# K and V of batches 1 to 3 as five F32R products over 128 rows, with Q and K split by Pool

**Profile.** How to read it: one execution, slowest core, us unless ns; L and a number is a source line. 1 busy time by engine, 2 the same in 40 slices (tenths; PEclk the granted TensorE clock), 3 DMA queues, 4 the chain that set the end, 5 groups by cost and what they waited for, 6 DMA issues and landing times. The chain is left out here.

```text
span 1111.2 us, 14834 instructions
## 1 busy us (share of the span) xinstructions
PE 1072.6 (97%) x5510; PEld 520.5 (47%) x5510; DVE 657.9 (59%) x909; ACT 574.2 (52%) x1065; POOL 141.3 (13%) x156
## 2 busy tenths in 40 slices
PE   5889999999999999999999999998999999999998
PEld 2443435344434433433534443334566666666665
DVE  3988776886677798577598578420562222222226
ACT  2147776776667777577687667762211111111111
POOL 4013000003000003000000040020002333333210
PEclk9989999999999999999999999998999999999999
DMA  6451120320202302202022020110851111111125
GB/s 164 102 142 35 25 60 1 103 60 1 59 12 49 93 16 57 60 1 60 1 59 61 1 59 2 58 57 1 296 180 35 48 48 43 43 48 48 38 71 177
DMA packets 37495, 68.74 MB, mean 62 GB/s; under 512 B 6385, under 2 KB 22770, under 8 KB 37426
## 3 DMA queue, kind: packets, MB, share of 16 engines
q1 hardware_dynamic: 30352, 55.19, 19.0%
q0 software_dynamic: 3744, 10.23, 3.0%
q10 hardware_dynamic: 3330, 2.38, 0.8%
HBM read 32.34 MB, written 9.31 MB: 37 GB/s over the span
## 5 line engine op out<-in xcount | busy, mean ns | idle before, releaser
L570 ACT ACTIVATE probs<-ring_ps 128x512 f32<-128x512 f32 (+1 forms) x832 | 443.0, 597 | 138.9 <-PE ring_ps L720 134.1
L835 DVE TENSOR_REDUCE mpart<-s_ps 128x2 f32<-128x1024 f32 x384 | 457.9, 1220 | 94.8 <-PE s_ps L707 94.7
L720 PE MATMUL ring_ps<-qst,kst 64*128 64x512 f32 (+1 forms) x832 | 233.3, 465 | 4.0 <-ACT probs L570 3.3
L735 PE MATMUL pv_ps<-probs,vp 128*32 128x512 f32 (+2 forms) x1664 | 222.3, 607 | 0.7 <-ACT probs L570 0.7
L720 PEld LDWEIGHTS ring_ps<-qst,kst 64*128 64x128 f32 (+1 forms) x832 | 100.4, 181 | 218.4 <-ACT probs L570 110.9
L707 PE MATMUL s_ps<-kst,qst 63*128 63x512 f32 (+1 forms) x1024 | 182.3, 400 | 8.4 <-DVE mpart L835 6.9
L1056 ACT ACTIVATE s_sb<-gu_ps 128x512 f32<-128x512 f32 x55 | 32.9, 597 | 255.0 <-PE gu_ps L1147 255.0
L1147 PE MATMUL gu_ps<-wgu,xbT 128*128 x312 | 140.3, 592 | 0.0
L1314 DVE TENSOR_TENSOR h_sb<-s_sb,gu_ps 128x512 f32<-128x512 f32 x55 | 37.8, 687 | 168.6 <-ACT s_sb L1056 168.6
L707 PEld LDWEIGHTS s_ps<-kst,qst 63*128 63x128 f32 x1024 | 92.2, 186 | 81.0 <-DVE mpart L835 55.6
L1147 PEld LDWEIGHTS gu_ps<-wgu,xbT 128*128 128x128 f32 x312 | 59.3, 190 | 58.0 <-issue 56.0
(11 more groups left out here) (153 smaller groups left out, 705.0 us busy)
## 6 DMA issues: line engine op xcount, KB each, us to landing
kst<-parts SPq DMA_DIRECT2D x45, 401.0 KB, 5.4
qst<-parts SPq DMA_DIRECT2D x48, 128.0 KB, 4.5
wgu<-in_WgT SPq DMA_DIRECT2D x16, 256.0 KB, 8.4
wgu<-in_WuT SPq DMA_DIRECT2D x16, 256.0 KB, 8.4
wd<-in_WdT SPq DMA_DIRECT2D x8, 512.0 KB, 9.6
wgu<-picked SPq DMA_DIRECT2D x8, 512.0 KB, 7.6
cold<-in_ctxT SPq DMA_DIRECT2D x3, 800.5 KB, 4.1
x<-in_x SPq DMA_DIRECT2D x4, 512.0 KB, 6.6
```

Of the source, the lines that this page charges most:

```text
L570: nc.scalar.activation(probs[0:w, m % NPB, h, :], ring_ps[0:w, bank(("st", idx)), :], ACT.Exp, scale=SCALE).then_inc(exp_done, 1)
L720: nc.tensor.matmul(ring_ps[0:w, bank(("st", idx)), :], kst[u % NKB][rows, h // 2, mt * P:mt * P + w], qst[u % NKB][rows, h // 2, :], start ...
L735: last = nc.tensor.matmul(pv_ps[32 * h:32 * h + c1 - c0, :], values[:, c0:c1], probs[0:w, m % NPB, h, :], start=(mt == 0), stop=(mt == MT ...
L835: nc.vector.tensor_reduce(mpart[:, :, p, t, q], s_ps[:, n % NSP], AX.X, ALU.max).then_inc(s_free, 1)
```

**Starting point.**

| | before |
|---|---|
| median of 3 runs | 1112.49 us |
| the profiled execution, its time | 1112.9 us |
| the profiled execution, its span | 1111.2 us |
| TensorE busy (PE) | 1072.6 us, 97% |
| VectorE busy (DVE) | 657.9 us, 59% |
| ScalarE busy (ACT) | 574.2 us, 52% |
| Pool busy | 141.3 us, 13% |
| 340 to 375 us of the span: PE, DVE, ACT, Pool busy | 34.79, 22.46, 23.13, 0.00 us |
| granted TensorE clock, mean and in 340 to 375 us | 0.994 and 1.00 of full speed |
| K products (L639), 128 records | 53.0 us busy |
| V products (L604), 208 records | 53.8 us busy |

**Reference program.**

```python
# x: 4 x 512 x 256, ctx: 4 x 1601 x 192, 16 heads of 16
xn = layernorm(x)
q, k, v = xn @ Wq + bq, ctx @ Wk + bk, ctx @ Wv + bv
out = softmax(q @ k.T / 4) @ v            # per head
x = x + tanh(g_xattn) * (relu(out @ W1 + b1) @ W2 + b2)
# then: x = x + tanh(g_ffn) * (shared expert + top 2 of 8 experts of layernorm(x))
```

**Patch.** For batches 1 to 3 the weights and the context are split into F32R high and low parts by Pool (round, then subtract in place). The products of K and V are then five F32R ones over 128 rows: high by high, high by low, low by high for the first 128 rows of the context; for the other 64 rows the context is loaded twice, so that one tile holds the high parts over the low parts, and two products with doubled weights cover all of it. bv moves from the row of ones to ScalarE's copy of the attention's output. Q and K of these batches are emptied once by ScalarE in float32, and Pool makes the high and the low part from that in SBUF; VectorE has no part in it. The quarters of the keys become 402, 402, 400 and 400. Batch 0 goes as before, but for the zeros in the padding, the cuts and bv.

```diff
-KCH = MP // 4
+KCUT = (0, 402, 804, 1204, MP)
...
+    def on_act(job):
+        return job[0] in ("XT", "V", "OT", "W1") or (job[0] in ("Q", "K") and job[1] > 0)
...
-        QK_LOADS, W_LOADS = 5, 11
+        QK_LOADS, W_LOADS = 6, 12
...
-                for dst, r0, r1 in ((c0, 0, P), (c1, P, C)):
+                for dst, r0, r1 in ((c0, 0, P), (c1[0:C - P], P, C), (c1[C - P:P], P, C)):
...
-                sp.wait_ge(free_dve, max(freed["K", b, hg // 2, 3], freed["Q", b, hg // 2]))
+                if b == 0:
+                    sp.wait_ge(free_dve, max(freed["K", b, hg // 2, 3], freed["Q", b, hg // 2]))
+                else:
+                    sp.wait_ge(qk_lo, max(parts_at["K", b, hg // 2, 3], parts_at["Q", b, hg // 2]))
...
+            def round_to(hi, raw, done):
+                nc.gpsimd.tensor_scalar(hi, raw, 1.0, None, ALU.mult).then_inc(done, 1)
+            def rest_of(lo, raw, hi, done):
+                nc.gpsimd.tensor_tensor(lo, raw, hi.bitcast(F32), ALU.subtract).then_inc(done, 1)
...
+            def part_ctx(b, q):
+                cols = slice(KCUT[q], KCUT[q + 1])
+                pool.wait_ge(ctx_loaded, 64 + 96 * b)
+                round_to(c0_hi[:, cols], c0[:, cols], ctx_hi)
+                round_to(c1_both[:, cols], c1[:, cols], ctx_hi)
+                pool.wait_ge(ctx_hi, 8 * (b - 1) + 2 * (q + 1))
+                rest_of(c0_lo[:, cols], c0[:, cols], c0_hi[:, cols], ctx_lo)
+                pool.wait_ge(ctx_lo, 8 * (b - 1) + 2 * q + 1)
+                rest_of(c1_both[C - P:P, cols], c1[C - P:P, cols], c1_both[C - P:P, cols], ctx_lo)
+                pool.wait_ge(ctx_lo, 8 * (b - 1) + 2 * (q + 1))
+
+            def halve(job):
...
+                pool.wait_ge(free_act, freed[job])
+                nc.gpsimd.tensor_scalar(hi, lo.bitcast(F32), 1.0, None, ALU.mult).then_inc(qk_hi, 1)
+                pool.wait_ge(qk_hi, parts_at[job])
+                nc.gpsimd.tensor_tensor(lo, lo.bitcast(F32), hi.bitcast(F32), ALU.subtract).then_inc(qk_lo, 1)
...
                 b, hg = divmod(u, 4)
+                if hg == 1 and b + 1 < B:
+                    for q in range(4):
+                        part_ctx(b + 1, q)
+                    for job in parted:
+                        if job[1] == b + 1:
+                            halve(job)
...
+                        nc.scalar.activation(kc[:, dt, 1, cols].bitcast(F32), slot[:, 0:KCUT[q + 1] - KCUT[q]], ACT.Identity,
+                                             bias=bk[:, dt:dt + 1]).then_inc(free_act, 1)
...
-                for k, (c, wv) in enumerate(((c0, wv0), (c1, wv1))):
+                products = (((c0, wv0), (c1, wv1)) if b == 0 else
+                            ((c0_hi, wv0_hi), (c0_hi, wv0_lo), (c0_lo, wv0_hi),
+                             (c1_both, wv1_twice), (c1_both, wv1_lo)))
...
+                        pe.wait_ge(w_lo, 4)
+                        pe.wait_ge(ctx_lo, 8 * (b - 1) + 2 * (q + 1))
+                        products = ((wk0_hi, c0_hi), (wk0_lo, c0_hi), (wk0_hi, c0_lo),
+                                    (wk1_twice, c1_both), (wk1_lo, c1_both))
```

More of the change, by code:

```diff
@@ L188, in build @@
         parts = kept("parts", [P, 4 * (N + MP)])
+        with nc.sbuf_tensor("c0_lo", [P, MP], F32R) as c0_lo:
+            pass
         cold = kept("cold", [P, 2 * MP])
@@ L197, in build @@
         shared = (xn2, xn2T, wgu_s, wd_s, wr, rb, logit)
-        attention(nc, I, x1, stats, mv, veps, power, rstd, tg, ident, rows_dram, parts, cold, shared)
+        attention(nc, I, x1, stats, mv, veps, power, rstd, tg, ident, rows_dram, parts, cold, c0_lo, shared)
         experts(nc, I, O, x1, stats, mv, veps, power, rstd, tg, ident, rows_dram, picked_dram, shared)
@@ L220, in attention @@
 def attention(nc, I, x1, stats, mv, veps, power, rstd, tg, ident, rows_dram,
-              parts, cold, shared):
+              parts, cold, c0_lo, shared):
     xn2, xn2T, wgu_s, wd_s, wr, rb, logit = shared
@@ L247, in bank_owner @@
         return ring[n - NR] if n >= NR else None
-    by_act = [job for job in order if job[0] in ("XT", "V", "OT", "W1")]
-    by_dve = [job for job in order if job[0] not in ("XT", "V", "OT", "W1")]
-    leading = [job for job in order if job[0] in ("Q", "K")]
+    def on_act(job):
+        return job[0] in ("XT", "V", "OT", "W1") or (job[0] in ("Q", "K") and job[1] > 0)
+    by_act = [job for job in order if on_act(job)]
+    by_dve = [job for job in order if not on_act(job)]
+    leading = [job for job in order if job[0] in ("Q", "K") and job[1] == 0]
+    parted = [job for job in order if job[0] in ("Q", "K") and job[1] > 0]
+    parts_at = {job: n + 1 for n, job in enumerate(parted)}
     freed = {job: n + 1 for jobs in (by_act, by_dve) for n, job in enumerate(jobs)}
@@ L273, in attention @@
         wq = sb("wq", [P, 2, D])
-        wk0, wk1 = sb("wk0", [P, D]), sb("wk1", [P, D])
-        wv0, wv1 = sb("wv0", [P, D]), sb("wv1", [P, D])
+        with nc.sbuf_tensor("w_rest", [P, 4 * D], F32R) as w_rest:
+            wk0_lo, wv0_lo, wk1_lo, wv1_lo = (w_rest[:, i * D:(i + 1) * D] for i in range(4))
+        w_kv = sb("w_kv", [P, 4 * D])
+        wk0, wv0, wk1, wv1 = (w_kv[:, i * D:(i + 1) * D] for i in range(4))
         bq, bk, b1 = sb("bq", [P, 2]), sb("bk", [P, 2]), sb("b1", [P, F1 // P])
@@ L280, in attention @@
         c0, c1 = cold[:, 0:MP], cold[:, MP:2 * MP]
+        c0_hi, c1_both = sb("c0_hi", [P, MP], F32R), sb("c1_both", [P, MP], F32R)
+        wk0_hi, wv0_hi = sb("wk0_hi", [P, D], F32R), sb("wv0_hi", [P, D], F32R)
+        wk1_twice, wv1_twice = sb("wk1_twice", [P, D], F32R), sb("wv1_twice", [P, D], F32R)
+        bv = sb("bv", [P, 2])
         xn = sb("xn", [P, NT, D])
@@ L306, in attention @@
         half_loaded = sem("half_loaded")
+        ctx_hi, ctx_lo = sem("ctx_hi"), sem("ctx_lo")
+        w_hi, w_lo = sem("w_hi"), sem("w_lo")
         padded = sem("padded")
@@ L311, in attention @@
         hi_ready = sem("hi_ready")
+        qk_hi, qk_lo = sem("qk_hi"), sem("qk_lo")
         xn_ready = sem("xn_ready")
@@ L341, in load_ctx @@
             def load_ctx(b):
-                if b > 0:
-                    sp.wait_ge(job_full, count(("V", b - 1, VJOBS - 1)))
-                for dst, r0, r1 in ((c0, 0, P), (c1, P, C)):
-                    sp.dma_start(dst[0:r1 - r0, 0:M], I["ctxT"][b, r0:r1, :]).then_inc(ctx_loaded, 16)
-                    sp.dma_start(dst[0:r1 - r0, M:MP], I["ctxT"][b, r0:r1, 2 * M - MP:M]).then_inc(ctx_loaded, 16)
-            cut = 2 * KCH
+                sp.wait_ge(job_full, count(("V", b - 1, VJOBS - 1)))
+                for dst, r0, r1 in ((c0, 0, P), (c1[0:C - P], P, C), (c1[C - P:P], P, C)):
+                    sp.dma_start(dst[:, 0:M], I["ctxT"][b, r0:r1, :]).then_inc(ctx_loaded, 16)
+                    sp.dma_start(dst[:, M:MP], I["ctxT"][b, r0:r1, 2 * M - MP:M]).then_inc(ctx_loaded, 16)
+            cut = KCUT[2]
             sp.dma_start(c0[:, 0:cut], I["ctxT"][0, 0:P, 0:cut]).then_inc(ctx_begun, 16)
@@ L357, in load_first_stacks @@
             def load_first_stacks():
-                half = slice(0, 2 * KCH)
-                rest = slice(2 * KCH, MP)
+                half = slice(0, KCUT[2])
+                rest = slice(KCUT[2], MP)
                 sp.wait_ge(free_dve, freed["K", 0, 0, 1])
@@ L470, in _ @@
             add_bias(1)
+            def round_to(hi, raw, done):
+                nc.gpsimd.tensor_scalar(hi, raw, 1.0, None, ALU.mult).then_inc(done, 1)
+            def rest_of(lo, raw, hi, done):
+                nc.gpsimd.tensor_tensor(lo, raw, hi.bitcast(F32), ALU.subtract).then_inc(done, 1)
+            pool.wait_ge(job_full, count(("V", 0, VJOBS - 1)))
+            for raw, hi in ((wk0, wk0_hi), (wv0, wv0_hi), (wk1, wk1_twice), (wv1, wv1_twice)):
+                round_to(hi[:], raw, w_hi)
+            pool.wait_ge(w_hi, 4)
+            for raw, hi, lo in ((wk0, wk0_hi, wk0_lo), (wv0, wv0_hi, wv0_lo),
+                                (wk1, wk1_twice, wk1_lo), (wv1, wv1_twice, wv1_lo)):
+                rest_of(lo, raw, hi[:], w_lo)
+            def part_ctx(b, q):
[9 more added lines that the diff above has]
+            def halve(job):
+                if job[0] == "Q":
+                    hi, lo = qc[:, job[2], 0, :], qc[:, job[2], 1, :]
+                else:
+                    _, _, dt, q = job
+                    cols = slice(KCUT[q], KCUT[q + 1])
+                    hi, lo = kc[:, dt, 0, cols], kc[:, dt, 1, cols]
+                pool.wait_ge(free_act, freed[job])
+                nc.gpsimd.tensor_scalar(hi, lo.bitcast(F32), 1.0, None, ALU.mult).then_inc(qk_hi, 1)
+                pool.wait_ge(qk_hi, parts_at[job])
+                nc.gpsimd.tensor_tensor(lo, lo.bitcast(F32), hi.bitcast(F32), ALU.subtract).then_inc(qk_lo, 1)
             for u in range(UNITS):
                 b, hg = divmod(u, 4)
+                if hg == 1 and b + 1 < B:
[4 more added lines that the diff above has]
+                            halve(job)
```

(65 more changed lines are left out.)

**Predicted.** The prediction took TensorE to bound the kernel where the change acts; K and V jobs saving 11 and 11 us, 22 us in all, gave 1090 us, range 1076 to 1106.

**Outcome.** Run time went down by 1.6%.

| | before | after |
|---|---|---|
| median | 1112.12 us (1111.2 to 1116.11, 4 runs) | 1095.39 us (1093.64 to 1096.37, 4 runs) |
| ratio after to before | | 0.9841, 95% interval 0.9814 to 0.9869 |
| the profiled execution, its span | 1111.2 us | 1091.9 us |
| granted TensorE clock, mean of the profiled execution | 0.994 | 0.991 |
| Pool busy | 141.3 us | 272.6 us |

The change is faster by 1.6%: 16.7 us between the medians, 19.3 us between the two profiled spans. The forecast was 1090 us with a range of 1076 to 1106.

What follows compares the result with a forecast made beforehand.

Steps and rivals of the forecast that it cites:

- What bounds the loop: Attention's K and V jobs, batches 1 to 3: TensorE, busy 34.79 of 35 us, bounds; its savings leave the time.
- The size of a product: K and V jobs: about the middle taken for an F32R product over 128 rows, saving 11 and 11 us.
- two bounds: F32R product, whole or half paired time: 0.27/0.17 us for 402/256 columns; K saves 5 to 21 us, V 4 to 21.
- VectorE and the banks: Batches 1 to 3: VectorE loses 30 small jobs and banks come free one engine earlier; counted as nothing.
- Pool: Splitting on Pool: some 24 us per batch's context, 3 us a K job against about 4 us; should keep up.
- The start: Start of the kernel: one more weight load may cost up to 1 us.
- The step that missed: Whole kernel: the 22 us saved on TensorE in K and V jobs come off the time, giving 1090 us.
- The rival: K and V jobs: five products as long as today's records against four, adding 9 and 9 us, 1131 us; slower 0.08.

Runs made afterwards that it cites:

- four products: The changed kernel with the last of the five products left out in K and V of batches 1 to 3: 1084.6 us, ratio 0.9734 to the kernel before.

**Why the prediction was right in direction and mechanism, and 5 us too low.**

The main cause of the measured outcome, 1112.12 to 1095.39 us: TensorE sets the pace of the attention's loop, and the jobs of K and V in batches 1 to 3 take it 20.9 us less, as five F32R products end sooner than four float32 records. With these products alone, Q and K emptied as before, the kernel took 1094.1 us; with the new emptying alone it took 1112.78 us, against 1113.91 us for the kernel before beside both.

**What bounds the loop.** The prediction said that TensorE does, and that what a K or V job gives up leaves the time job by job. Right: the loop became 22.5 us shorter for 20.9 us less in the jobs, and with one of the five products left out another 9.1 us went for 9.2 us less in the jobs. The rest of the 22.5 us fits a stretch at lowered clock near 70 to 76 us that was deeper in the profiled execution before (0.57 against 0.72): with the products alone this stretch was as deep as before (0.58), and the loop was 21.3 us shorter.

**The size of a product.** It had no row for an F32R product over all 128 rows and took about the middle between two bounds from paired products over 63 rows: 11 us for K and 11 for V. Measured 10.4 and 10.5 us. The bounds were wide, some 9 to 42 us together, so that the middle came this near is luck in part. Its reason for the middle, that each product still loads weights, does not show as a price of its own: in a V job the products follow each other after 0.12 us, with a load of 0.19 us running beside each. And a job is not five equal products: inside a job one F32R product takes 0.18 us for 402 columns and 0.12 us for 256, and the two ends of a job take some 0.2 us more. That held before as well, where a record took 0.34 us inside a K job and 0.22 us inside a V job, and 0.1 us more at either end.

A float32 product of two records thus took 0.67 and 0.43 us inside a job, 3.7 times as long as an F32R one. The Trainium skill, page FP8 and Floating Point Precision, section TensorE Precision Notes, counts four passes through the array for true float32. The trace comes near it with its 3.7. The Trainium skill, page TensorE: Matmul & The Clock Gate, section Back-to-back issue gap, gives N / 2.4 + 2.5 ns at full clock as the gap of an isolated product of N columns, by estimate 170 and 109 ns here, and says that this over-counts in a stream at large N. In this trace products in a stream do not fall below that gap: they follow each other after 182 and 117 ns, some 10 ns more.

**VectorE and the banks.** It counted nothing for VectorE's 30 jobs less and for banks that come free one engine sooner. Right: alone they gave a ratio of 0.9997 (0.9975 to 1.0019).

**Pool.** It expected some 24 us for the context of a batch and 3 us for a K job, and that Pool keeps up. Right, a little dear: a K job costs Pool 1.23 + 1.05 = 2.3 us against a step of 3.4 us, the context of batch 1 took 19 us (102.8 to 121.7) and was ready 7 us before the first K job at 128.7 us. Its price came from a scaling by two operands, 1.22 us for 256 columns; the rounding by one constant takes 0.86 us for as many. TensorE shows no wait for Pool in the list of its waits. In the groups of Pool after, the idle time ahead of these pieces is Pool's own waiting for ScalarE:

```profile
L527 POOL TENSOR_SCALAR parts<-parts 128x402 fp32r<-128x402 f32 x12 | 14.7, 1229 | 11.2 <-ACT parts L603 11.2
...
L529 POOL TENSOR_TENSOR parts<-parts 128x402 fp32r<-128x402 f32 x12 | 12.6, 1049 | 1.0
```

**The start.** The prediction let one more weight load, six instead of five ahead of the first product, cost up to 1 us. In the profiled execution after, the first product starts 2.5 us later than before (timelines, before and then after):

```profile
11.47 3.01 PE L639 MATMUL ring_ps<-cold,wk 128*128 128x401 f32 x4 [11.47 <-DMA bq<-in_bq]
```

```profile
14.00 3.02 PE L723 MATMUL ring_ps<-cold,w_kv 128*128 128x402 f32 x4 [14.00 <-DMA bq<-in_bq]
```

With the same loads it starts at 12.31 us with the products alone, 12.12 with the emptying alone and 11.86 with four products; a second execution of the kernel before has 11.79 us. Even the 2.5 us are gone before the units begin: the tile of V of batch 0 that starts at 41.38 us before starts at 41.14 us after. The 0.8 us by which the units then begin later come behind that, in the stretch of clock 0.72 at 40 to 46 us, which the execution before lacks: the tile of V that starts at 48.15 us before starts at 48.98 us after. So the load cost nothing that reaches the units; with four products and the same loads they begin at 61.1 us, as before.

**The step that missed** is the last one, that 22 us of TensorE come off the whole time. It took the clock outside the loop as unchanged. In the profiled execution after, 2.4 us of the loop's 22.5 went back behind it, where the clock was 0.54 over 11 us at the end of the attention and 0.72 over 6 us soon after, against 0.57 over 8 us before, and 0.8 us ahead of it: 19.3 us are left. The executions after had mean clocks of 0.984 to 0.991, the 29 executions before 0.989 to 0.995; at like clocks the spans differ by some 20 and 22 us between the middle values, near the forecast. The loss behind the loop does not stand in one execution alone: with the products alone and with four products it was 3.6 us, while the kernel before, once more, and the emptying alone lost nothing there (405.5 and 405.6 us, against 405.5). So it goes with the F32R products, in one profiled execution of each kernel; why the clock falls more often with them is not settled. About 1.8 us more lie in the reference: 19 further executions of the kernel before had a median of 1113.91 instead of 1112.12 us.

**The rival** let a full-height F32R product last as long as a float32 record, 0.385 and 0.24 us, and ended at 1131 us. It fell with the 0.18 and 0.12 us. (Inside a job the record before took 0.34 and 0.22 us; the rival's prices were a job's time divided by its records.)

**What to carry to other kernels.**

Where one engine is busy for the whole of a loop, cost a change by that engine's start-to-start distances, job by job: here 20.9 us less in the jobs gave 22.5 us in the loop. Work that moves among engines with time to spare (here 131 us more on Pool) is then neither gain nor cost, as long as its results are there before they are asked for. Forecast the whole time with the clock beside the sum: behind the loop, where next to nothing in the program had changed, the three kernels with F32R products gave 2.4 to 3.6 us back to stretches at half clock.

**What the runs showed of the hardware.**

- A product's cost is not its share of the job: with five products in 1.11 us one costs 0.18 us, and about 0.1 us more is spent at either end, next to the products over half the rows (0.29 us for the first, 0.28 for the last). The float32 jobs before show the same (0.44, 0.34, 0.34 and 0.43 us from start to start), and where a K job of batch 0 stands behind a product over all rows, at 21.80 us, its first record takes 0.34 us as the others do. Leaving one of five out gave 9.1 us in the loop where a fifth of the jobs' time is 10.7.
- Pool's one-input scaling to F32R is slower than its two-input difference: 1.23 us against 1.05 us for 402 columns on 128 rows. The difference on 64 rows takes as long, 1.04 us.
- Two executions of one and the same kernel differ by up to 7 us with the granted clock: 1109.4 us of span at 0.994 and 1116.4 at 0.989.
